# Four transformer layers in one kernel: the residual on 120 partitions, the experts' down-projections with tokens on partitions, the third layer's first keys early, and matmuls in TensorE's waits

### What is the reference?

```
x = x + attention0(layernorm(x), ctx)      # 16 heads of 8, softmax over 1500 keys
x = x + cell(layernorm(x))                 # recurrent gate cell over the 8 batches, tanh(x wo + c uo + bo)
x = x + attention1(layernorm(x), ctx, mask)
x = x + experts1(layernorm(x))             # 8 experts 128 -> 512 -> 128, gelu, top 2 by a softmax gate
x = x + attention2(layernorm(x), ctx)      # only the 32 largest of 1500 scores count
x = x + experts2(layernorm(x))             # 8 experts and a shared one, 128 -> 256 -> 128; gate of two layers
x = x + attention3(ctx, layernorm(x))      # 16 heads of 64, keys from context and latents
x = x + linear3(layernorm(x))              # W plus a low-rank part, bias
```

### What does the change do?

- `X`, `XN` and the gate's tensors are held on 120 partitions: the even batch of a pair on 0 to 55, the odd one on 64 to 119, four pairs. `XNT` has 64 columns a batch, 56 of them in use. A LayerNorm has 4 of each operation, not 8, and 4 transposes of 120 columns. `X` is cleared first, and goes in and out in two transfers.
- The experts' down-projection takes 120 tokens as the stationary operand and `W2` as the moving one, so its result has tokens on partitions. The gate is applied after it, by VectorE, into `X`. The products, the row copies, the copy of the sum and its transposes are gone. The gate is needed only after the first expert's matmuls, and the expert matmuls no longer stand behind it.
- The context `CT` and `NAT` of the third attention's batch 0 are loaded during the second attention, and `first_keys` makes its keys at the end of that attention, ahead of the fourth LayerNorm's transposes; ScalarE copies them out between that LayerNorm's square root and its last copy.
- `fill(n)` issues n matmuls of 448 columns whose result nobody reads, at places where TensorE waits: in `ln_pe`, around the first scores of the second attention, ahead of the third, and in the drain of the fourth. In the cell a smaller one stands in five of the eight steps.
- The pair's `add` of the fourth attention is one operation, not three; the last stage has 12 matmuls, not 24.

```diff
-        X = sb("X", [NQ, NB, D])
+        X = sb("X", [ROWS, NG, D])          # ROWS = 120, NG = 4
+            sp.wait_ge(S("x_clear"), 1)
+            for to, of in halves(A["x"]):
+                sp.dma_start(to, of).then_inc(S("x_in"), 16)
...
-            sp.wait_ge(S("ct_used1"), NB)
-            sp.wait_ge(S("moe_done"), 1)
-            with sp.Fori(0, NB) as b:
+            sp.wait_ge(S("ct_used1"), NB - 1)
+            transposed(0, CT[:, :], "ct_in2")
+            keep(NB - 1)
+            context(0, NAT[:, :, :], "nat_in2")
+            weights3(0)
+            with sp.Fori(1, NB) as b:
...
+            def fill(n, bank=None):
+                o = TR[:, 1, 0:T] if bank is None else bank
+                for _ in range(n):
+                    pe.matmul(o, ident[:, :], ones[:, 0:1].to_broadcast([128, T]), start=True, stop=True)
-            def ln_pe(k, src):
+            def ln_pe(k, src, waiting=0):
+                fill(waiting, PS[:, 3, 0:T] if k in (2, 4, 6) else None)
                 pe.wait_ge(S("xn_ready"), k + 1)
-                for b in range(NB):
-                    mm = pe.transpose(PM[:, b * NQ:(b + 1) * NQ], src[:, b, :], ident[0:NQ, 0:NQ])
+                for g in range(NG):
+                    mm = pe.transpose(PM[:, g * 128:g * 128 + ROWS], src[:, g, :], ident[0:ROWS, 0:ROWS])
...
+                    fill(2, PS[:, 3, 0:T])
                     for k in range(ahead_of):
                         scores(0, k)
+                        fill(1, PS[:, 3, 0:T])
...
                         sums_spread(u - 1)
+                        fill(4)
...
+            def first_keys():
+                pe.wait_ge(S("ct_in2"), 16)
+                pe.wait_ge(S("taken1"), TILES_B * NB)
+                for n in range(3):
+                    pe.matmul(PS[:, n, 0:500], tw["L2_xattn_Wk"], CT[:, n * 500:(n + 1) * 500],
+                              start=True, stop=True).then_inc(S("k_ps2"), 1)
...
+                def down(e):
+                    pe.wait_ge(S("gelu_ready"), done + (e + 1) * per)
+                    if e >= 2:
+                        pe.wait_ge(S("expert_in"), edone + e - 1)
+                    for g in range(NG):
+                        for k in range(per):
+                            mm = pe.matmul(TR[0:ROWS, e % 2, g * D:(g + 1) * D],
+                                           rows_of(HF[:, (e * per + k) % HRING, :], g),
+                                           w2[:, e, k, :], start=(k == 0), stop=(k == per - 1))
+                    mm.then_inc(S("expert_ps"), 1)
...
+                for e in range(1, NEXP + which):
+                    for k in range(per):
+                        up(e * per + k)
+                    down(e - 1)
...
-            ln_pe(2, XN)
+            ln_pe(2, XN, 6)
+            first_keys()
             ln_pe(3, XN)
-            ln_pe(4, XN)
+            ln_pe(4, XN, 3)
             project_q(2)
+            fill(3)
             top_pe()
-            ln_pe(5, XN)
+            ln_pe(5, XN, 3)
-            ln_pe(6, XN)
-            ln_pe(7, XN2)
+            ln_pe(6, XN, 3)
+            ln_pe(7, XN2, 2)
-            ln_pe(8, XN)
+            ln_pe(8, XN, 2)
...
+                for e in range(NEXP):
+                    dve.wait_ge(S("expert_ps"), edone + e + 1)
+                    for g in range(NG):
+                        ins = dve.scalar_tensor_tensor(X[:, g, :], TR[0:ROWS, e % 2, g * D:(g + 1) * D],
+                                                       gt[:, g, e:e + 1], X[:, g, :], ALU.mult, ALU.add)
```

More of the change, by code:

```diff
@@ L732, in rows_pe, with prepare @@
                 ahead_of = RING - 1
-                def prepare(o, b, par, turn_, what, after):
+                def prepare(o, b, par, turn_, what, after, row=0):
                     kind, n = what
@@ L1185, in step @@
                         turn_weights(b)
-                for n in range(3):
-                    keys(0, 0, n)
                 scores(0, 0)
@@ L1275, in moe_pe @@
                 pe.wait_ge(S("const_late"), 1)
-                blocks = moe_blocks(which)
+                blocks, per = moe_blocks(which), blocks_per(which)
                 w1, w2, b2 = (w1a, w2a, b2a) if which == 0 else (w1b, w2b, b2b)
-                if which == 0:
-                    pe.wait_ge(S("w_moe1"), 16 * 6)
-                    for b in range(NB):
-                        o = PO[0:NQ, b * NEXP:(b + 1) * NEXP]
-                        pe.matmul(o, XNT[:, b * NQ:(b + 1) * NQ], wg1[:, :], start=True, stop=False)
-                        mm = pe.matmul(o, ones[0:1, 0:NQ], grow[:, 0, :], start=False, stop=True)
-                else:
-                    pe.wait_ge(S("w_moe2"), 16 * 12)
+                done, edone = (len(moe_blocks(0)), NEXP) if which else (0, 0)
@@ L1296, in moe_pe @@
                 mm.then_inc(S("lg_ps"), 1)
-                pe.wait_ge(S("gate_ready"), which + 1)
-                for b in range(NB):
-                    mm = pe.transpose(PO[0:NEXP, b * NQ:(b + 1) * NQ], gt[:, b, :], ident[0:NQ, 0:NQ])
-                mm.then_inc(S("gt_ps"), 1)
-                pe.wait_ge(S("gt_ready"), which + 1)
-                done = len(moe_blocks(0)) if which else 0
-                edone = NEXP if which else 0
-                acc = PM[:, 0:T]
-                pe.matmul(acc, b2[:, :], GT[:, :], start=True, stop=False, skip_group_check=True)
@@ L1306, in moe_pe @@
-                if which:
-                    pe.matmul(acc, bs2[:, :], ones[0:1, 0:1].to_broadcast([1, T]), start=False, stop=False,
-                              skip_group_check=True)
-                def down(i):
-                    e, k = blocks[i]
-                    pe.wait_ge(S("hg_ready"), done + i + 1)
-                    pe.matmul(acc, w2[:, e, k, :], HG[:, i % 3, :], start=False,
-                              stop=(i == len(blocks) - 1), skip_group_check=True).then_inc(S("down_ps"), 1)
@@ L1690, in step @@
                         values_in(b + 1)
-                for n in range(3):
-                    keys_out(0, 0, n)
                 right_out(0, 0)
```

352 lines of the change are left out of this document (197 added, 155 removed).

### Where does the old version spend its time?

How to read it: one execution, slowest core, us unless ns; L and a number is a source line. 1 busy time by engine, 2 the same in 40 slices (tenths; PEclk the granted TensorE clock), 3 DMA queues, 4 the chain that set the end, 5 groups by cost and what they waited for, 6 DMA issues and landing times.

```text
span 2022.8 us, 32995 instructions
## 1 busy us (share of the span) xinstructions
PE 1672.9 (83%) x11132; PEld 947.7 (47%) x11132; DVE 1399.9 (69%) x2442; ACT 1034.4 (51%) x1531; POOL 714.4 (35%) x334
## 2 busy tenths in 40 slices
PE   5999899699999886676767776777577899999996
PEld 3666566456666542243434333343333344444443
DVE  3666665356565532899999999999622877777762
ACT  3566556356666622455555455555323655555541
POOL 3000050052434001476766766666502332222220
PEclk8999999789999987788788888787668999999997
DMA  3101041011121003101101011010000000000000
GB/s 101 47 32 43 33 127 47 16 55 70 46 80 41 16 0 85 31 1 36 30 8 36 4 32 36 4 32 21 1 0 1 30 16 16 15 15 15 0 0 5
DMA packets 20698, 62.10 MB, mean 31 GB/s; under 512 B 3397, under 2 KB 10614, under 8 KB 20600
## 3 DMA queue, kind: packets, MB, share of 16 engines
q1 hardware_dynamic: 17576, 53.50, 7.8%
q0 software_dynamic: 3024, 7.40, 1.4%
HBM read 48.38 MB, written 12.52 MB: 30 GB/s over the span
## 4 chain that ended last, share of the span: by engine, by line
PE 60%; issue 15%; DVE 15%; ACT 5%; POOL 2%; DMA 1%; DVEq 1%; SPq 0%; ACTq 0%; POOLq 0%
PE TR L801 8%; PE PS L924 8%; PE PS L785 7%; DVE m L2118 5%; PE PS L1108 4%; PE PO L819 4%; PE PM L951 4%; PE PO L951 4%; PE PS L753 3%; PE PS L1325 2%; DVE VV L2122 2%; DVE ACC L2122 2%; PE PS L748 2%; PE PM L1313 2%; PE PS L965 1%
## 5 line engine op out<-in xcount | busy, mean ns | idle before, releaser
L1108 PE MATMUL PS<-KTT,QP 128*128 128x500 f32 x336 | 240.2, 873 | 141.8 <-ACT ST L1633 127.1
L642 POOL TENSOR_SCALAR ST<-ST,limit 128x1500 f32<-128x1500 f32 x56 | 227.6, 4065 | 214.8 <-DVE limit L2182 214.8
L801 PE MATMUL TR<-ident,ST 112*125 112x112 f32 x1536 | 222.2, 281 | 1.5 <-issue 0.8
L801 PEld LDWEIGHTS TR<-ident,ST 112*125 112x125 f32 x1536 | 193.8, 191 | 60.8 <-issue 58.9
L1455 ACT ACTIVATE ST<-TR 125x448 f32<-125x448 f32 x256 | 138.6, 542 | 152.2 <-PE TR L801 152.2
L1108 PEld LDWEIGHTS PS<-KTT,QP 128*128 128x128 f32 x336 | 87.9, 277 | 261.3 <-issue 146.3
L2118 DVE MAX8 m<-VV 128x8 f32<-128x750 f32 x224 | 203.0, 927 | 0.0
L1446 ACT ACTIVATE ST<-ST,least_r 112x1500 f32<-112x1500 f32 x128 | 196.7, 1537 | 7.4 <-DVE least_r L1850 7.4
L646 POOL TENSOR_TENSOR ST<-ST 128x1500 f32<-128x1500 f32 x56 | 188.6, 3368 | 15.6 <-POOL ST L642 15.6
L1540 ACT ACTIVATE ST<-PS 125x448 f32<-125x448 f32 (+1 forms) x208 | 112.3, 542 | 156.8 <-PE PS L924 156.5
L524 POOL TENSOR_TENSOR QP<-ACC,hm 128x672 f32<-128x672 f32 x16 | 20.8, 1306 | 471.0 <-PE PS L785 360.1
(11 more groups left out here) (339 smaller groups left out, 3102.7 us busy)
## 6 DMA issues: line engine op xcount, KB each, us to landing
NAT<-in_ctx SPq DMA_DIRECT2D x20, 750.0 KB
CT<-ctx_transposed SPq DMA_DIRECT2D x12, 750.0 KB, 10.5
ctx_transposed<-CT SPq DMA_DIRECT2D x8, 750.0 KB, 3.3
ctx_normal<-NAT SPq DMA_DIRECT2D x8, 750.0 KB
NAT<-ctx_normal SPq DMA_DIRECT2D x8, 750.0 KB
big<-in_L_ffn_W POOLq DMA_DIRECT2D x2, 2048.0 KB, 13.2
ST<-in_ctx SPq DMA_DIRECT2D x4, 750.0 KB
ST<-ctx_transposed SPq DMA_DIRECT2D x4, 750.0 KB, 4.3
```

Of the source, the lines that this page charges most:

```text
L642: pool.tensor_scalar(P[:, k % 2, :], SC[:, k % 2, :], limit[:, k % 2:k % 2 + 1], None, ALU.is_ge).then_inc(S("reached"), 1)
L801: mm = pe.transpose(TR[0:CK, (k + r) % 2, m * PAIR:(m + 1) * PAIR], RP[0:PAIR, k % RING, c * CK:(c + 1) * CK], ident[0:PAIR, 0:PAIR])
L1108: mm = pe.matmul(PS[:, n, 0:500], QP[:, par, 128 * j:128 * j + 128], KTT[:, par, n * 500:(n + 1) * 500], start=True, stop=True)
```

### How fast was the old version?

| what | value |
|---|---|
| median of 3 runs | 2024.72 us |
| the profiled execution's own time | 2024.52 us |
| its span, first to last instruction | 2022.8 us |
| mean granted TensorE clock | 0.894 of full speed |
| busy: PE, DVE, ACT, POOL | 83%, 69%, 51%, 35% |

### What happened to the run time?

Faster: a run takes 3.5% less time than it did.

The changed kernel takes 1953.49 us (median of 4 runs, 1952.64 to 1954.73) against 2024.28: a ratio of 0.9653, 95% interval 0.9636 to 0.9669, 71 us less. The forecast was 1937 in 1916 to 1962. The profiled execution has a span of 1950.7 (before 2022.8) and a mean granted clock of 0.921 (0.894).

What follows compares the result with a forecast made beforehand. VectorE was taken to bound the third attention and TensorE the expert stages, with nothing full at the low-clock joints between. Gains summed to 87.6 us off a profiled 2024.5, giving 1937, range 1916 to 1962.

Steps and rivals of the forecast that it cites:

- the rivals of 1981 and 2078: Expert down passes: weight loads not hidden, 1981 (chance 0.04); also low clock through both expert stages, 2078 (0.03).
- that of 1949: Third attention: keys come early but its first tile waits for something else; 12 of 18 us go, 1949, chance 0.07.
- the fifth LayerNorm: From the last down matmul to the third attention's first tile: 16.5 us plus 1.5 for the tile, taken as 18.
- the joints: Stretches between the attention and expert stages, where no engine is full and TensorE's clock is mainly 1.2 GHz; summed one by one.
- The 2.0 us that the prediction takes: Start and end: fixed cost per transfer; halves of `X` one behind the other would make the sum some 3 us worse, 1940.
- Loops of the attentions: Loops of all four attentions: additions to `X` change in partitions, not columns, so a gain of nothing.
- the first experts' term: First experts, from the transposes' end (706.35) to finished `X` (783.49): 77.1 us become 61.0, gain taken as 16.5.
- the bound at the low clock: Last down matmul to the third attention's first scores: 12.4 us at the low clock, 9.4 at the high one.
- the first tile: Third attention's first tile: 4.74 us falls to 2.6 at the high clock, of which 1.5 was counted as gain.
- the forecast's own 1920 to 1952: Whole kernel: range of the forecast case itself, chance 0.70; expert stages 4 either way, joints' clock 6, end 3.
- The rival of fills that hold nothing: Cell, joints and end: added matmuls do not hold the clock, 24 us worse, 1961, chance 0.16.
- the forecast's -1.1: Start: SP's first transfer waits for the clearing of `X` and SP issues one transfer more, a loss of 1.1 us.

### Why was the prediction right, and where not?

**Right by steps.** Down passes took 0.114 with their loads inside and no load in the open: the rivals of 1981 and 2078 fell, and so did that of 1949, since early keys are worth 16. The Trainium skill (TensorE: Matmul & The Clock Gate, Part 3) says in one sentence that a load overlaps matmuls in flight only where the row group differs, and in another of the same part that a load into the background weight buffer goes ahead as well; the 3.46 us of loads inside 3.66 of passes speak against the first for these shapes. But for the fifth LayerNorm, the joints came out within 1.3 each: half the operations took half the time on VectorE (1.64 to 0.87, 2.13 to 1.11; 1.60 in the fifth LayerNorm), and the added matmuls held the clock at most of them. (In the prices, 3.36 / 2 is 1.68, not 1.6; the late fills took 1.62 each.) The fourth LayerNorm is late on TensorE, by the keys, as said.

**X in two halves.** The start lost 1.2, by the clearing and one more issue, not by the transfers: from SP's issue to VectorE's first statistics it is 2.8 us with two halves, and 2.9 with one (0.82 in the earlier trace rows to 3.70).

```profile
3.70 1.64 DVE L1807 BATCH_NORM_STATS2 st<-X 56x6 f32<-56x128 f32 x8 [1.67 <-DMA X<-in_x]
```

```profile
1.51 0.85 SPq L381 DMA_DIRECT2D X<-in_x  x2
...
4.27 0.87 DVE L1864 BATCH_NORM_STATS2 st<-X 120x6 f32<-120x128 f32 x4 [1.66 <-DMA X<-in_x]
```

So the reading that each half would add a fixed cost of its own is not borne out. What the Trainium skill states (DMA: Bandwidth & Descriptors, Rules for kernel authors), that two transfers to disjoint partition halves serialize and bring nothing, is not contradicted: two halves took as long as the whole. The 2.0 us that the prediction takes from the same page of the Trainium skill stand in its anatomy section, on transfers that GpSimd issues; SP issues these.

**The step that failed** is the last of the change: "Loops of the attentions: the additions to `X` change in partitions, not in columns: nothing." Its sign, "Loops of all four attentions as long as before to 1 us", failed with it. The work is the same, as said. The time is not: 13.4 of the 15.5 us that the sum was too good. The stage was read as full on VectorE (617.82 of 656), but between its own marks 33 us of it were idle, and I did not ask what ends that idle time:

```profile
814.17:1464.83 650.66, 453.83 (x2700) 249.76 (x2700) 617.65 (x1096) 337.47 (x454) 426.13 (x118) 0.82 0.07 21
```

In the trace of before there stood a stall of 1.4 to 1.6 us once a turn of the loop, and 11.3 us of waits for scores that ran at the low clock. Of the 13.4, 4.8 are stalls and 6.2 waits; 2.4 are in neither (VectorE's busy time is 1.8 more). The stalls are the change's: they are long in all six traces with 1056 instructions ahead of VectorE's loop. Of the waits this is less sure: they were 11.3 and 16.5 in the two traces with the old code, and 15.5 to 17.5 in the five of the new code with neither the loop moved nor the clock held.

**The mis-sized term** is the fifth LayerNorm's: 15.1 for 18. Of the 2.9 that are missing, 1.6 were counted twice: the 27.9 us begin at the last down matmul (780.6), while the first experts' term already ran to the finished `X` (783.49), 2.9 before and 1.3 after. Another 1.1 is the clock: the first scores came 12.5 us behind the last down matmul (12.4 had been the bound at the low clock), where I gave 11.4; the fills ran at the low clock, 4.85, and the scores started 2.9 behind `queries`. The last 0.2 is the first tile, which won 1.3 up to VectorE's first read, not 1.5. Without these fills only 0.5 is won, since the scores then run slower.

**Chance.** The measured 1953.49 lies outside the forecast's own 1920 to 1952. It lies inside the stated range because that range reached on to the rivals' 1949 and 1961, and neither rival came true; the 13.4 us came from a stage priced at nothing, so that being inside is in part luck. The rival of fills that hold nothing was priced at 24; without them it is 15.3 more. Stretches that an edit does not touch vary from kernel to kernel: the one up to the cell's first matmul ends at 360.1 to 363.1 in the seven kernels with the changed kernel's start, so that its -1.2 met the forecast's -1.1 in part by chance.

**Open.** The stall is 3.3 to 3.9 us with 1056 instructions ahead of the loop (six traces) and 1.1 to 1.6 with 1144, 1238 or 1312 (eight). That moving the loop in the changed kernel takes the long stall away is shown, and that the long one is a second load of code; which places need it is not, since 1056 and 1312 differ by 256 and in the code ahead. What makes more tiles late after the change is open too. It is not that many more of them meet the low clock: 44 of 56 tiles have scores of over 4 us in the changed kernel and 40 in the kernel before, but VectorE waits for 18 of them, not 11.

### What carries over to other kernels?

A stage that a program leaves alone still changes when what surrounds it does: of a stage "full" on one engine, list what ends its idle time before you forecast nothing for it. Filling a wait with matmuls pays most where they end before what they wait for, and the dose matters: two a tile gave 9 us, four gave 2. Put work that needs no input of the moment (here the low-rank product) where the engines wait, not ahead of a square root: with two more added matmuls it was 3.4 us of the end. Before you explain one trace by an edit, look how much the untouched stretches differ between traces.

### What did the runs show that was not expected?

- Empty instructions can make a kernel faster: 92 on VectorE in idle time, 1953.5 to 1946.0, by one load of code less at each turn of a later loop and by shorter waits in it.
- The order of the first transfers counts: with X behind the first context, TensorE's first transposes start at 13.8 us, not 15.6 to 16.4, and the first read of scores comes at 25.8 to 29.6, not 29.0 to 32.0.
- With all of it, 1918.35 us, ratio to before 0.9476 (0.9460 to 0.9491): 35 us below the changed kernel; 21.6 of it is the third attention (664.1 to 642.5), the stage that the change did not touch.
